# A two-layer graph network on one core: first stage reordered, round stores issued by SyncE

**Trace summary.** How to read it: one execution, slowest core, us unless ns; L and a number is a source line. 1 busy time by engine, 2 the same in 40 slices (tenths; PEclk the granted TensorE clock), 3 DMA queues, 4 the chain that set the end, 5 groups by cost and what they waited for, 6 DMA issues and landing times. The chain is left out here.

```text
span 1886.9 us, 48791 instructions
## 1 busy us (share of the span) xinstructions
PE 1754.2 (93%) x20864; PEld 1331.4 (71%) x20864; DVE 1515.1 (80%) x1888; ACT 1173.1 (62%) x1511; POOL 41.3 (2%) x77
## 2 busy tenths in 40 slices
PE   6799969999999999999999999995999899999998
PEld 3444449999999999999999999993444344444443
DVE  6777459999999999999999999975777677777774
ACT  4433359989888989898989899964777311100100
POOL 0001100000000000000000000000000000000000
PEclk8999989999999999999999999997999999999999
DMA  8846326454565454564443533334554743334331
GB/s 268 296 166 231 135 97 249 157 168 149 172 218 180 145 175 150 172 246 170 155 167 109 177 111 106 96 93 134 178 178 134 184 111 104 106 105 97 110 85 39
DMA packets 189331, 288.94 MB, mean 153 GB/s; under 512 B 80088, under 2 KB 112856, under 8 KB 180024
## 3 DMA queue, kind: packets, MB, share of 16 engines
q1 hardware_dynamic: 152376, 231.90, 38.7%
q0 software_dynamic: 10192, 39.07, 5.9%
q10 hardware_dynamic: 26672, 16.80, 3.0%
HBM read 219.44 MB, written 68.29 MB: 152 GB/s over the span
## 5 line engine op out<-in xcount | busy, mean ns | idle before, releaser
L926 PE MATMUL PS<-vt,mp 128*128 128x130 f16 (+1 forms) x8192 | 924.5, 221 | 56.5 <-ACT acc L792 40.4
L926 PE MATMUL PS<-vt,mm 128*128 128x130 f16 (+1 forms) x8192 | 949.0, 221 | 0.0
L782 ACT ACTIVATE stp<-srow,bias_j 128x1024 fp8e4<-128x1024 f32 x768 | 807.9, 1143 | 118.8 <-DVE o_sb L892 109.8
L926 PEld LDWEIGHTS PS<-vt,mp 128*128 128x128 fp8e4 x8192 | 711.6, 99 | 61.2 <-issue 61.0
L926 PEld LDWEIGHTS PS<-vt,mm 128*128 128x128 fp8e4 x8192 | 712.2, 98 | 0.0
L850 DVE TENSOR_TENSOR mp<-stp,region 128x1024 int32<-128x1024 int32 x256 | 312.7, 1221 | 55.7 <-ACT stp L782 38.8
L856 DVE TENSOR_TENSOR mm<-mp,region 128x1024 int32<-128x1024 int32 x256 | 312.0, 1219 | 0.0
L1395 ACT ACTIVATE region<-PS 128x512 f32<-128x512 f32 x64 | 38.2, 597 | 354.0 <-PE PS L1281 354.0
L1281 PE MATMUL PS<-gt,fused 128*128 128x512 f16 x1024 | 226.2, 379 | 0.0
L834 DVE TENSOR_SCALAR stp<-srow,negd_j 128x1024 uint8<-128x1024 f32 x256 | 191.4, 748 | 5.7 <-PEq L266 5.7
L1281 PEld LDWEIGHTS PS<-gt,fused 128*128 128x128 fp8e4 x1024 | 100.2, 98 | 120.8
(11 more groups left out here) (157 smaller groups left out, 1236.8 us busy)
## 6 DMA issues: line engine op xcount, KB each, us to landing
vt<-vals_dram SPq DMA_DIRECT2D x256, 272.0 KB, 3.0
adj_in<-in_adj_dram SPq DMA_DIRECT2D x64, 1024.0 KB, 5.5
vals_dram<-parts POOLq DMA_DIRECT2D x16, 1088.0 KB, 5.1
srow<-s_rows_dram SPq DMA_DIRECT2D x32, 512.0 KB, 4.3
maskT_dram<-region SPq DMA_DIRECT2D x8, 2048.0 KB, 10.4
region<-maskT_dram SPq DMA_DIRECT2D x16, 1024.0 KB, 12.3
region<-x_self_dram POOLq DMA_DIRECT2D x32, 512.0 KB, 5.0
attn_dram<-o_sb ACTq DMA_DIRECT2D x32, 256.0 KB, 2.3
```

What stands on the lines that cost most here:

```text
L782: last = nc.scalar.activation(stp[:, n % SRING, j, :].bitcast(FP8), srow[:, r % 2, :], ACT.Relu, bias=bias_j[:, h, t:t + 1], scale=BIG, sa ...
L926: last = nc.tensor.matmul(PS[:, k, o:o + n], branch[:, g % RING, j, q // 2 * P:(q // 2 + 1) * P].bitcast(FP8), vt[:, t, v:v + n], start=fi ...
```

**Starting point.**

- median of 3 runs (range): 1888.99 us (1888.49 to 1889.66)
- the profiled execution: its time, its span: 1888.65 us, 1886.9 us
- granted TensorE clock, mean: 0.975
- TensorE busy: 1754.2 us (93%)
- VectorE busy: 1515.1 us (80%)
- ScalarE busy: 1173.1 us (62%)

**Computes.**

```
h = relu(layernorm(x))                       # layer 0: attention, 8 heads of 64
h = (h @ W.T).reshape(n, 8, 64)
e = leaky_relu(e_src[:, None] + e_dst[None]) # e_src, e_dst: h times a_src, a_dst
e = where(adj + eye > 0, e, -inf)
x = x + einsum('ijh,jhd->ihd', softmax(e, 1), h)

h = relu(layernorm(x))                       # layer 1: mean over neighbours
agg = (adj > 0) @ h / max(degree, 1)
out = concat([h @ W_self + b_self, agg @ W_nb + b_nb]) @ W_comb + b_comb
x = x + relu(out)
```

**Modification.** Five things are changed together.

- **Identity.** VectorE sets `identf` to zero, ScalarE stores it to DRAM, writes ones onto the diagonal there with a second transfer and loads it back with a third; each waits for the one before. `a_col` and `loops` are issued behind them. VectorE copies `identf` into `identb` and `identh`, ahead of its copies into `a_blk`. GpSimd keeps only `pack`. TensorE's first two `transposes` stand ahead of the product with `a_blk`.
- **Products between mask tiles.** The last three mask tiles stand behind the products of tiles 0, 1 and 2.
- **Values.** `value` writes both factors' halves interleaved by head, so that `high` and `rest` are one instruction of 1024 elements per tile instead of two of 512. `parts` has four buffers of one tile; GpSimd stores each tile by itself and no longer waits for the last stores.
- **Pieces.** Pieces 0 to 8 stand behind products 19 to 27, one each; 9 to 14 behind products 28 to 30, two each; 15 to 17 (`NLATE = 3`) open the attention's block. SP loads their inputs.
- **Stores.** The round's store is issued by SP in its loads for the round after the next.

The core of the diff:

```diff
+                    act.wait_ge(ident_set, 2)
+                    act.dma_start(ident_d, identf[:]).then_inc(ident_in, 16)
+                    act.wait_ge(ident_in, 16)
+                    with nc.allow_non_contiguous_dma(reason="ones on the diagonal"):
+                        act.dma_start(bass.AP(tensor=ident_d.tensor, offset=0, ap=[[P + 1, P], [1, 1]]), one[:]).then_inc(ident_in, 16)
+                    act.wait_ge(ident_in, 32)
+                    act.dma_start(identf[:], ident_d).then_inc(ident_in, 16)
                     with nc.allow_non_contiguous_dma(reason="columns of the attention vectors"):
                         for i, a in enumerate((a_dst, a_src)):
                             act.dma_start(a_col[:, i], a.rearrange("h d -> (h d)").rearrange("(c p) -> p c", p=P)).then_inc(a_in, 16)
...
                     statistics(0)
+                    dve.wait_ge(ident_in, 48)
+                    nc.vector.tensor_copy(identb[:], identf[:]).then_inc(ident_set, 1)
+                    nc.vector.tensor_copy(identh[:], identf[:]).then_inc(ident_set, 1)
                     dve.wait_ge(a_cleared, 1)
                     dve.wait_ge(a_in, 32)
...
-                    mask_tile(MA)
-                    mask_tile(MA + 1)
-                    mask_tile(MA + 2)
                     for t in range(NT):
                         product(t)
-                        if t >= FUSE0:
-                            for n in range(3 * (t - FUSE0), 3 * (t - FUSE0) + 3):
-                                fuse(n)
+                        if t < KB - MA:
+                            mask_tile(MA + t)
+                        for n in FUSE_AT.get(t, ()):
+                            fuse(pe, n, B_F)
...
-                    for i in range(2):
-                        pool.wait_ge(vals_out[i], 16 * NT // 4)
...
+                    def store(r):
+                        sp.wait_ge(join, (r + 1) * JOIN)
+                        sp.dma_start(attn[r // H * (KB // 2):(r // H + 1) * (KB // 2), r % H].rearrange("u p c -> p u c"),
+                                     o_sb[:].rearrange("p (u k) c -> p u (k c)", k=2)).then_inc(o_out, 16)
+                    for g in range(6, NG):
+                        for i in range(4):
+                            sp.wait_ge(vals_out[i], 16 * (g + 1))
+                        load_values(sp, 0, g)
                     for r in range(1, R):
                         for g in range(NG):
                             next_values(r, g)
+                            if r >= 2 and g == 4:
+                                store(r - 2)
...
                             if r >= 1 and g == 4:
                                 copy_out(r - 1)
-                            if r >= 1 and g == 7:
-                                store(r - 1)
                             steps(r, g)
+                            if r == 0 and g < NLATE:
+                                fused_out(act, 2 * NF - NLATE + g, B_LATE)
...
                         minus(n)
+                        if n < NLATE:
+                            weight_rest(dve, 2 * NF - NLATE + n, B_LATE)
...
+                    for n in range(2 * NF - NLATE, 2 * NF):
+                        fuse(pe, n, B_LATE)
+                    pe.wait_ge(w_low, 2 * FC)
                     with pe.Fori(0, NB - 1) as b:
```

More of the change, by code:

```diff
@@ L140, in build @@
         cast_done, mask_ready, packed, stage_ready = (sem(n) for n in ("cast_done", "mask_ready", "packed", "stage_ready"))
-        vals_out = [sem(f"vals_out{i}") for i in range(2)]
+        vals_out = [sem(f"vals_out{i}") for i in range(4)]
         s_out = sem("s_out")
@@ new lines, in build, with low_parts @@
+        NF = 9
+        FUSE_AT = {t: (t - W_FREE - 3,) for t in range(W_FREE + 3, W_FREE + 3 + NF)}
+        for i in range(3):
+            FUSE_AT[W_FREE + 3 + NF + i] = (NF + 2 * i, NF + 2 * i + 1)
+        NLATE = 3
+        B_LATE = B_M
+        wp_in = [sem(f"wp_in{i}") for i in range(2)]
+        wc_in = [sem(f"wc_in{i}") for i in range(2)]
+        wide, fused_ps, fused_copied, w_low = (sem(n) for n in ("wide", "fused_ps", "fused_copied", "w_low"))
+        def low_parts(n):
+            return sum(i % NF > FC for i in range(n))
@@ new lines, in fuse @@
+        def fuse(pe, n, first_bank):
+            i, m = n // NF, n % NF
+            bank = PS[:, first_bank + n % 2, :]
+            if n >= 2:
+                pe.wait_ge(fused_copied, n - 1)
+                if low_parts(n - 1):
+                    pe.wait_ge(w_low, low_parts(n - 1))
+            if m < FC:
+                pe.wait_ge(wp_in[i], 16)
+                for c in range(FC):
+                    last = nc.tensor.transpose(bank[:, c * P:(c + 1) * P], Wp[:, c, m * P:(m + 1) * P], identf[:])
+            elif m == FC:
+                pe.wait_ge(wc_in[i], 16)
+                pe.wait_ge(wide, 1)
+                for c in range(FC):
+                    last = nc.tensor.matmul(bank, bwide[:, i * FC + c, :], Wc[:, c, :], start=c == 0, stop=c == FC - 1)
+            else:
+                k = m - FC - 1
+                pe.wait_ge(fused_copied, i * NF + FC)
+                for c in range(FC):
+                    last = nc.tensor.matmul(bank, WpT[:, c, k * P:(k + 1) * P], Wc[:, c, :], start=c == 0, stop=c == FC - 1)
+            last.then_inc(fused_ps, 1)
@@ L209, in build @@
             red = sb(ctx, "red", [P, 1], F32)
+            one = sb(ctx, "one", [P, 1], F32)
             stats = bias_row[:, 0:6 * NT].rearrange("p (t c) -> p t c", c=6)
@@ new lines, in high @@
+                        act.wait_ge(val_ready, t + 1)
+                        nc.scalar.activation(part(t, 0), val_words(t), ACT.Copy,
+                                             scale=1.0 / LSCALE).then_inc(hi_ready, 1)
+                        ends = parts[:, t % 4].rearrange("p h (s v) -> p (h s) v", s=2)[:, :, D:D + DE + 1:DE]
+                        last = nc.scalar.activation(ends, den[:, t].rearrange("p h s i -> p (h s) i"), ACT.Copy)
+                        last.then_inc(hi_ready, 1)
@@ L658, in _ @@
                     last.then_inc(w_ps, 1)
+                    transposes(0)
+                    transposes(1)
                     pe.wait_ge(a_set, 4)
@@ L763, in _ @@
                                 next_srow(r + 1)
+                    store(R - 2)
                     sp.wait_ge(mm_ready, R * NG)
@@ L770, in _ @@
                     load_attention(sp, 0, 0)
+                    store(R - 1)
+                    sp.wait_ge(o_out, R * 16)
                 @block.scalar
```

243 lines of the change are left out of this document (99 added, 144 removed).

**Estimate beforehand.** The prediction took the loop over ScalarE's store to bound attention rounds and TensorE most of the first stage; -4.7 + 11.5 + 14.8 + 3.4 - 9.3 + 45.9 = 61.6 off 1888.65 gave 1827 us, own range 1812 to 1840, stated range 1811 to 1857.

**After the run.** The kernel now needs 2.3% less time.

| | before | after |
|---|---|---|
| median of the runs (range) | 1888.74 us | 1846.59 us (1842.2 to 1847.57) |
| ratio, 95% interval | | 0.9772 [0.9755, 0.9789] |
| the profiled execution: time, span | 1888.65, 1886.9 us | 1847.22, 1845.3 us |
| granted TensorE clock, mean | 0.975 | 0.978 |
| first matmul of the attention | 269.98 us | 269.68 us |

The kernel is 42 us faster and 20 us short of the forecast. 1846.59 us lies inside the stated range of 1811 to 1857, but outside the forecast's own range of 1812 to 1840 and next to the 1850 of rival 1. The table says where to look: the whole gain lies between the first and the last matmul of the attention. The four parts of the change ahead of it win next to nothing together: the attention's block begins 11.6 us earlier than before (251.88 us against 263.46), and its first matmul comes 11.3 us later into the block.

A forecast was written before the change was run, and what follows sets the result against it.

The forecast's parts named there:

- rival 1: Attention: another wait takes the store's place and half of the saving is lost, 1850 us; chance 0.12.
- identity: Start of the first stage: the chain of three transfers makes the copies to `a_blk` late, -4.7 us (-3 to -8).
- products between mask tiles: First stage: products 0, 1 and 2 fill TensorE's gaps between mask tiles, +11.5 us (6 to 12).
- pieces: First stage: three pieces leave for the next block and waits for transposed pieces go, +14.8 us (10.4 if waits stay).
- block end: End of the first stage: the block no longer waits for GpSimd's last store, +3.4 us.
- opening: Start of the attention's block: the moved pieces delay TensorE's first matmul, -9.3 us (-6 to -11).
- store on SP: Attention rounds: ScalarE's wait for `o_sb` goes and TensorE's 29.98 us set the round, +45.9 us (37 to 52).
- 2.3 to 4 us each: Identity, first stage: assumed time for each of the three chained transfers.
- I keep the 9.7: Identity, first stage: the second half of `a_col` still lands 9.7 us after its issue.
- rival 2: Attention: the store's move saves only its issue, 11.8 us, as `mp_ready` holds ScalarE as long; 1861 us, chance 0.09.
- Rival 3: First stage: stores of single tiles bound the products at 4.5 us a tile, 1856 us; chance 0.06.
- Rival 4: Attention: SP stands at the store and its loads behind come late, slower than before, 1935 us; chance 0.04.

The follow-up runs named there:

- experiment 1: Changed kernel with the identity part alone undone (GpSimd makes the identities, attention vectors' columns first on ScalarE's queue): 1833.67 us.
- Experiment 4: Changed kernel with ScalarE issuing the two transfers of the attention vectors' columns ahead of the identity's chain, not behind it: 1841.32 us.
- experiment 9: Changed kernel with the three mask tiles put ahead of all products again: 1857.24 us.
- Experiment 6: Changed kernel with the last two of the 32 stores of values issued by SP instead of GpSimd, with their own semaphore: 1843.51 us.
- experiment 10: Changed kernel with the three late pieces back in the first stage and the last tile's low half ahead of theirs: 1838.47 us.
- Experiment 2: Kernel before the change with only the round's store moved to SP: 1848.00 us.
- experiment 3: Changed kernel with the round's store back on ScalarE: 1884.83 us.
- experiment 5: Changed kernel with TensorE's outer loop over blocks of eight rounds written out: 1839.80 us.
- experiment 8: Changed kernel with TensorE's outer loop written out and one of VectorE's eight step tiles a round moved to ScalarE: 1836.16 us.
- experiment 7: Changed kernel with TensorE's wait for the weights' last low half moved from ahead of the attention's loop to the first mask-tile packing: 1838.72 us.

**Why the prediction was right in its direction and 20 us off in its size.**

Of the signs that the prediction named, those of the attention came: copies 29.8 us apart, no wait of ScalarE for `o_sb`. Those ahead of it did not: the copies to `a_blk` ran at 24.0 and not near 18, the attention's block began at 251.9 and not near 238, its first matmul came at 269.68 and not near 254. The sum was 61.6 us and the spans differ by 41.6. Where the 20.0 went, each line from the two traces:

| term of the sum | forecast | measured | difference |
|---|---|---|---|
| identity (to the diagonal transposes, 81.61 and 95.31) | -4.7 | -13.7 | -9.0 |
| products between mask tiles and pieces (from there to the last matmul of the stage, 172.3 and 147.1) | +26.3 | +25.2 | -1.1 |
| block end (9.6 and 9.5) | +3.4 | +0.1 | -3.3 |
| opening (6.5 and 17.8) | -9.3 | -11.3 | -2.0 |
| store on SP (1005.2 and 962.5) | +45.9 | +42.7 | -3.2 |
| layer 1 (611.7 and 613.1) | 0 | -1.4 | -1.4 |

Layer 1 takes between 611.6 and 613.7 us in the traces of all these kernels, so its 1.4 us are not shown to come from the change. The prediction's own range is too narrow for its bounds: with each at its worse end the sum is 37.8 us, which gives 1851 and not 1840. And the stated range of 1811 to 1857 holds the result with some luck, as its upper part was there for rival 1, whose mechanism did not come.

**The identity** was the step that failed most. Its bounds were -3 and -8, and it cost 13.7 in the trace and 12.9 by experiment 1. Two durations in it were wrong. "2.3 to 4 us each" came from a transfer in the attention, and the three took 4.0, 5.9 and 6.2. The transfer engines are full here (share 1.0 from 5 us on, 0.46 in the round of the earlier trace rows); that this is the reason is likely, but no run has the chain beside idle engines. "I keep the 9.7" for `a_col` held for transfers that are first on their queue; fourth and fifth, they took 9.4 and 11.9. Experiment 4 shows the same from the other side. So the copies came at 24.0 and not at 18.2, which is 5.8 of the 9.0 us. And a cost was left out: behind 5.65 us without work TensorE's granted clock was 0.50, and the product with `a_blk` took 3.0 us more.

**The products between mask tiles** (+11.5) and the **pieces** (+14.8) hold: experiment 9 gives 10.7 for the first, and the trace 25.2 for both together. Product 3 ran at a granted clock of 0.54 (113.3 to 117 us) and ended at 118.69, where the forecast's 103.2 and the 13.7 us of the late front make 116.9. VectorE took its value only at 122.60, not near 108, but then caught up with TensorE at 2.5 us a tile. TensorE's wait for transposed pieces, 4.4 us, is gone from its waits.

**The block end** failed in its mechanism: "the store is still on its way; its load is wanted only by group 7". The wait that the change removes from GpSimd's program is still there in effect. Experiment 6 shows it, as the same two stores issued by SP don't hold the block open.

**The opening** failed in size by 2.0 us, and came out near the -11 that the prediction gave for pieces at the lower level. The three pieces follow 9.7 us without a matmul; the first one runs at that level (0.58 from 251 to 258 us), so ScalarE, with the copy queued ahead of its steps, stands 3.02 us for it, and VectorE's second `plus` another 1.03 for those steps. The bigger point is that the move and its price were both in the sum (10.4 and 9.3) and nearly cancelled; experiment 10 shows that with the store under the pieces the kernel with unmoved pieces is 8.1 us faster.

**The store on SP** was right in mechanism: no wait for `o_sb`, rounds of 29.82 us where 29.98 was forecast, `vt` never late. Experiment 2 gives 41.6 us for it alone and experiment 3 38.2, so rival 2 (the issue's own time, 11.8 us) is out. The sentence of the Trainium skill that stood beside it ("DMA: Bandwidth & Descriptors", section "Issuing engines are not separate DMA queues") speaks of the time to initiate a transfer. The trace agrees that this is small, 0.38 us; here the issue carried a wait with it that was ten times as long. What took 3.2 us off the term is the jump at the end of a block of eight rounds: with the loop written out the attention takes 957.3 us, where the forecast's 45.9 make 959.3. In the kernel before TensorE stood there too, 3.06 and 3.41 us, but its wait for ScalarE, 1.89 us in other rounds, fell into that. Rival 1, half of the saving lost to another wait, did not come, though its ground was sound: VectorE needs 30.3 us a round (30.27 in the text), and as it seems only its lead hides that. Experiments 2 and 5 have stretches with rounds of 30.3, and experiment 8 has rounds of 29.82 throughout when VectorE is given less. Rival 3 did not come either: stores of single tiles landed after 3.9 us (median) and the products kept their pace. Rival 4 has no trace at all, since SP's loads of `vt` delayed no matmul.

**What to carry to other kernels.**

Price a transfer from rows of the same stretch of time and the same place in its queue: beside full transfer engines the transfers of a small dependent chain took 1.7 to 2.7 times the row taken from a quieter stretch, and everything queued behind the chain paid again. The round's store shows the same in small: 2.3 us from ScalarE's queue, 4.9 behind the loads of `vt` on SyncE's. When an engine's queue holds an issue that must wait, its move is worth what that wait costs the engine that sets the time, and not the issue. Before work is moved across a point where all engines meet, ask what that point itself waits for, and what the work could have covered there.

**What was not expected of the hardware.**

- The end of a block waits for a transfer issued by GpSimd that no instruction waits for (4.46 us of VectorE's time), and not for the same transfer issued by SP (0.55 us).
- TensorE stands 3.0 to 3.5 us at the jump back of the outer loop, and not when the code runs straight on (experiment 5). The Trainium skill, "Runtime: NRT & Kernel Launch", section "Instruction fetch mechanics", says that a taken branch to code that isn't at hand makes the engine fetch it first, and names this as one reason to unroll. The trace agrees for this jump, as the stall goes when the loop is written out; that the 3 us are a fetch, and not another cost of the jump, is not shown. The inner loop's jumps back, from round to round within a block, show no stall of this kind; why is open.
- Behind such a stall the granted clock fell to 0.52 in the kernel after (2.98 us of idle time) and stayed at 1.00 in experiment 7 (3.53 us). Within one execution of experiment 10 it did both, behind 2.95 and 2.97 us. So neither the length of the stall nor the kernel decides it alone; what does is open.
